# Order of work in a relational graph layer: GpSimd's low parts, the sums of x, and three small moves on ScalarE

## The diff under test

The change reorders instructions; none is added or left out.

- GpSimd, in each relation that makes an H: the four `low_w` of the next W come in one piece right behind the second `late_low`. Before, each was paired with one of the last three `late_low`, and the fourth came behind them all.
- GpSimd, once: the four `low_w` of the first late W come ahead of `x_sums`. ScalarE and VectorE take the high and low parts of x's sums all at the end of the first relation (unit 4), not spread over units 2 to 4.
- ScalarE: in the first group, the second room row is taken ahead of the first eviction of H and the load of bias 1 behind it; at the end of the first stage, A's last unit is evicted ahead of the last copy of the accumulator to its bank.

```diff
@@ gpsimd, relation
                 late_low(rnd, k, odd, 1)
-                for i in range(2, 2 + KD):
-                    low_w(rnd, k * 2 + (odd + 1), 1 - odd, i - 2)
-                    if i < NB:
-                        late_low(rnd, k, odd, i)
+                for i in range(KD):
+                    low_w(rnd, k * 2 + (odd + 1), 1 - odd, i)
+                for i in range(2, NB):
+                    late_low(rnd, k, odd, i)
@@ gpsimd, once
-                x_sums(rnd)
                 for k in range(KD):
                     low_w(rnd, 0, 0, k)
+                x_sums(rnd)
@@ scalar, first stage
                     if n == 0:
                         take_room(1)
-                        load_bias(rnd, 1)
...
+                    if n == 0:
+                        take_room(2)
                     if n == OVER_HOT:
...
                         Hb[:, n // NB, n % NB, 0, :], bank[n % NB][:, :], ACT.Copy).then_inc(h_hi, 1)
-                    if 2 * n + 2 < PAIRS:
+                    if n == 0:
+                        load_bias(rnd, 1)
+                    elif 2 * n + 2 < PAIRS:
                         take_room(2 * n + 2)
...
+                unit_out(rnd * UPR + NB - 1, NB - 1, 0)
                 take_acc(rnd, NB - 1)
-                unit_out(rnd * UPR + NB - 1, NB - 1, 0)
@@ scalar, first relation
-                    for i in ((), (), (0,), (1,), (2, 3))[j]:
+                    for i in range(4) if j == NB - 1 else ():
                         x_sum_high(rnd, i)
@@ vector, first relation
-                                for m in ((), (), (0,), (1,), (2, 3))[j]:
+                                for m in range(4) if j == NB - 1 else ():
                                     x_sum_low(rnd, m)
```

## The computation

```python
def _L0_gnn_ref(input, heads, tails, rel, W_self, b_self, W_rel, b_rel):
    h_self = input @ W_self.T + b_self                       # 625 x 512
    H_all = jnp.einsum('rod,nd->rno', W_rel, input) + b_rel[:, None, :]   # 16 x 625 x 512
    msg_to_heads = H_all[rel, tails]
    msg_to_tails = H_all[rel + R, heads]
    agg = jax.ops.segment_sum(msg_to_heads, heads, num_segments=N) \
        + jax.ops.segment_sum(msg_to_tails, tails, num_segments=N)
    return jax.nn.relu(h_self + agg)

x = _layernorm(x + _L0_gnn_ref(x, src, dst, edge_type_8, ...), axis=-1)   # 20625 edges, R = 8
```

## The kernel as it stood

| what | value |
|---|---|
| median of 3 runs | 447.73 us (447.06 to 447.82) |
| the profiled execution, its own time | 447.21 us |
| its span | 445.5 us |
| PE busy | 427.6 us, 96% |
| DVE / ACT / POOL busy | 314.7 / 212.4 / 224.5 us |
| PE L1308, steps of the late H | 216 of its matmuls in the costliest form, 34.3 us busy, 9.2 us idle before them |
| POOL L497, low parts of W | x28, 39.3 us busy, mean 1409 ns, shortest 1146 ns |
| chain that ended last | PE 83%, DVE 8%, issue 4%, POOL 2%, ACT 2% |

### One profiled run, no edit

One profiled execution on the slowest core, in us unless ns is written; L12 is line 12 of the kernel. 1 busy time (PEld: TensorE's weight loads), 2 busy tenths in 40 slices (PEclk: granted clock), 3 DMA queues, 4 the chain that ended last, 5 costly groups with the idle time before them and its releaser, 6 DMA issues.

```text
span 445.5 us, 8774 instructions
## 1 busy us (share of the span) xinstructions
PE 427.6 (96%) x2510; PEld 238.2 (53%) x2510; DVE 314.7 (71%) x706; ACT 212.4 (48%) x453; POOL 224.5 (50%) x209
## 2 busy tenths in 40 slices
PE   8999999999999999989989998998999899899995
PEld 5445555545555544546645664664566466466544
DVE  4998888988898985986577566648655774763144
ACT  6477676777776465324323512521352342144433
POOL 4156666676661002927169248627825943772500
PEclk9999999999999999999999999999999999999999
DMA  8833333143313326123121311312130140911011
GB/s 281 295 55 109 100 116 84 60 116 100 115 31 123 104 52 140 30 56 110 31 46 24 110 29 38 109 29 53 23 115 15 40 124 16 156 29 29 16 46 72
DMA packets 38037, 35.96 MB, mean 81 GB/s; under 512 B 30335, under 2 KB 30716, under 8 KB 35950
## 3 DMA queue, kind: packets, MB, share of 16 engines
q1 hardware_dynamic: 32942, 30.66, 26.7%
q10 hardware_dynamic: 2592, 4.72, 3.6%
q0 software_dynamic: 2464, 0.11, 0.5%
HBM read 27.54 MB, written 1.38 MB: 65 GB/s over the span
## 4 chain that ended last, share of the span: by engine, by line
PE 83%; DVE 8%; issue 4%; POOL 2%; ACT 2%; DVEq 1%; POOLq 0%; ACTq 0%
PE bank L1172 29%; PE bank L1332 24%; PE bank L1308 14%; DVE oh L1019 5%; PE bank L1356 5%; PE bank L1213 4%; PE bank L1193 2%; POOL whl L497 2%; PE bank L1236 2%; PE bank L1244 1%; PE bank L1182 1%; PE bank L1200 1%; DVE t L959 1%; ACT Hb L684 1%; DVE oh L1014 1%
## 5 line engine op out<-in xcount | busy, mean ns | idle before, releaser
L1332 PE MATMUL bank<-Hb 128*128 (+1 forms) x700 | 164.8, 379 | 0.0
L1172 PE MATMUL bank<-whl,XT 128*128 128x512 f16 x600 | 141.8, 379 | 0.0
L1332 PEld LDWEIGHTS bank<-Hb 128*128 128x128 f16 x700 | 68.1, 98 | 65.2
L565 POOL DMA_INDIRECT table<-code_i,table_at x76 | 75.6, 995 | 43.9 <-issue 43.9
L1019 DVE TENSOR_SCALAR oh<-iota,edges 128x210 f16<-128x210 f16 x240 | 87.2, 433 | 0.0
L1172 PEld LDWEIGHTS bank<-whl,XT 128*128 128x128 f16 x600 | 56.5, 97 | 55.4
L491 POOL TENSOR_TENSOR Hb<-t,Hb 128x512 f32 (+1 forms) x30 | 34.7, 1157 | 99.2 <-ACT Hb L684 99.2
L1014 DVE TENSOR_TENSOR oh<-iota,edges 128x768 f16<-128x768 f16 x40 | 50.6, 1266 | 39.0 <-PE bank L1213 38.9
L684 ACT ACTIVATE Hb<-t 128x512 f32 (+1 forms) x30 | 18.9, 630 | 116.3 <-DVE t L956 60.0
L1077 DVE TENSOR_TENSOR Hb<-bank,Hb 128x512 f16<-128x512 f32 x50 | 34.5, 691 | 14.3 <-ACT Hb L755 14.0
L755 ACT ACTIVATE Hb<-bank 128x512 f16<-128x512 f32 x50 | 29.8, 597 | 30.4 <-PE bank L1172 30.4
(11 more groups left out here) (112 smaller groups left out, 449.5 us busy)
## 6 DMA issues: line engine op xcount, KB each, us to landing
wf<-in_w_dram SPq DMA_DIRECT2D x16, 1024.0 KB, 4.9
bias<-in_b_dram ACTq DMA_DIRECT2D x17, 256.0 KB, 3.3
table<-code_i,table_at POOLq DMA_INDIRECT x76
wf<-in_w_dram SPq DMA_DIRECT2D x2, 512.0 KB, 7.4
acc<-in_xt_dram SPq DMA_DIRECT2D x1, 1024.0 KB, 5.7
Hb<-in_x_dram SPq DMA_DIRECT2D x1, 1024.0 KB
out_dram<-Hb SPq DMA_DIRECT2D x4, 256.0 KB
Hb<-in_xt_dram SPq DMA_DIRECT2D x3, 320.0 KB, 4.8
```

Source lines behind the costliest of these rows:

```text
L565: pool.indirect_dma_start(table, bass.IndirectOffsetOnAxis(table_at[:, j // STREAMS:j // STREAMS + 1], 0), code[:, j:j + 1], None, bounds_ ...
L1172: last = nc.tensor.matmul(dest[:, :], XT[:, k, xh, m * P:(m + 1) * P], whl[:, wslot, wh, k * D:(k + 1) * D], start=(k, xh, wh) == mm[0] an ...
L1332: last = nc.tensor.matmul(bank[nb][:, :], lhs[:, kb, nb * P:(nb + 1) * P], Hb[:, ds(slots[d], 1), kb, hl, :].rearrange("p a d -> p (a d)") ...
```

## Measured

Faster: a run takes 1.6% less time than it did.

The kernel after takes 440.34 us (median of 4 runs, 440.20 to 440.94), the kernel before beside it 447.75 us (447.06 to 447.82): 7.4 us less, a ratio of 0.984 (95% interval 0.983 to 0.985).

What follows compares the result with a forecast made beforehand. TensorE was taken to bound the kernel, busy 427.6 of 445.5 us. From 447.7 us, 5.0 was taken off for the five relations and 0 for the head, giving 442.7 us, range 440.3 to 445.6.

Steps and rivals of the forecast that it cites:

- Five relations win 4.5 to 6.5 us: Step 1 of late H in five relations: 0.9 to 1.3 us won each, since VectorE's taking of step 0 ends nearly unchanged.
- GpSimd's work is what slows VectorE there: Before step 1 of a late H: VectorE's six one-hot rows stay slow (4.24 us) because GpSimd still works then, on W's sums.
- The head: Up to step 1 of the first late H: ScalarE's moves give 0.5 and 0.6 us, swallowed there; 0, 1 us either side.
- VectorE's chain of x sums: At the first relation's end, before step 1 of the first late H: expected to hold that end at about 199.7 us.
- The way to a slower time: X sums push step 1 of the first late H back 1.5 us or more, VectorE gives nothing back: 449.2 us; slower 0.06.
- the x sums' series: First relation's end: four lows of 0.69 us with four waits of up to 0.70 us, some 5 us.

## Review

### Why the prediction was right in the large and wrong at the head

**The main cause.** The time fell because GpSimd no longer keeps W's low parts behind the late pieces of H. Before, TensorE waited 8.5 us in five relations at step 0 of a late H for the last of four low parts, which stood in GpSimd's program behind a piece of H that comes late in each relation. With the order in the relations alone changed, the kernel took 442.30 us against 447.79 before: 5.5 us of the 7.4. ScalarE's small moves alone (second room row and last unit of A taken first) took it to 445.95 us: 1.8 us. The x part alone (first low parts of W ahead of x's sums, and the sums' halves all at the first relation's end) gave 447.58 us, not told apart from before. The three sum to 7.5 us, so they hardly touch each other.

**Five relations win 4.5 to 6.5 us, not the 8.5 us of the wait: right.** The step of the prediction was that VectorE's taking of step 0, behind one-hot rows that GpSimd slows, would become the next thing that step 1 waits for. In the trace after, the wait for GpSimd is gone and new waits of 0.49 us (0.30 in the last relation) for VectorE stand at step 1. From step 1 of the first late H to that of the sixth the time fell from 190.27 to 184.79 us, by 5.5. Of the 3.0 us that did not reach the end, 2.3 stand in these five waits. Some 0.9 more stand ahead of step 3, which in three of the relations starts 9.07 to 9.12 us behind step 1 and before 8.79 to 8.81; the prediction did not have that place. (Together that is a little over 3.0, as 8.5 is itself a sum of listed waits.)

**GpSimd's work is what slows VectorE there: right, and shown.** Six one-hot rows take 4.35 us beside GpSimd's sums of W and 1.31 us when those sums are made over 16 of 256 columns, and the kernel then takes 434.66 us instead of 440.34. From step 1 of one late H to step 1 of the next it took 38.11 us before (238.13 to 276.24) and 37.03 us after (236.03 to 273.06): 1.08 us won where 0.9 to 1.3 was forecast.

**The head (the first stage up to step 1 of the first late H) wins 1.1 us, and VectorE's chain of x sums, held to end at 199.7 us, swallows it: wrong, this is the step that failed.** The term in the sum was 0 with 1 us to either side; 1.8 us was won. The step had two faults. First, the size: the two waits for ScalarE were read as worth 0.5 and 0.6 us, but from the first group of H to the last unit of the first A the new order takes 145.38 us against 146.26, 0.88 us less, and to the unit behind that 1.75 us less in all (147.40 against 149.15). Second, and worse, the end of VectorE's chain was held fixed at 199.7 us on the trace's clock. Its third set of one-hot rows in the first relation is released by TensorE, 160.50 us behind the first group of H before and 158.75 after, and from there to the end of the taking of step 0 it runs 20.76 us before and 20.72 after, so it moves with TensorE. With ScalarE's moves alone, step 1 of the first late H still waited 0.72 us for VectorE, no more than before, and all of 1.8 us reached the end. In the full change that wait is 1.46 us, and the stretch up to there is still 1.79 us shorter. The doubled wait is real, but with it a wait of 0.6 us for one-hot rows just ahead is gone; the x part alone (W's first low parts ahead of x's sums) shows the same two changes and no change of the time that can be told.

**The way to a slower time** was the x sums' series at the end of the first relation. It exists (three of the four low parts are preceded by 0.7 us each of waiting for ScalarE, and one-hot rows and the taking of step 0 stand behind them), and from the first to the end of the last it takes 4.84 us, near the 5 us forecast. It costs nothing net: the kernel took 447.58 us with it alone, and VectorE's chain was 20.72 us long against 20.76. Against the longer waits for ScalarE stand one-hot rows and a compare that take 1.6 us less in the new order (5.39 and 0.94 us against 5.91 and 2.02). The prediction had no term for that gain.

**The sum.** Forecast 442.7 us, 440.3 to 445.6; measured 440.34. The range held by 0.04 us only, and two of the four runs (440.20 and 440.23) lie below it: that it held is luck. The sum took 5.0 us for the five relations, where 5.5 was won, and 0 for the head, where 1.8 was won, outside that term's own bounds. With the two terms as measured it gives 447.7 - 5.5 - 1.8 = 440.4 us.

### What to carry to other kernels

An in-order engine that mixes work needed soon with work that becomes possible late should do first what is both ready and awaited. Price such a change by the new next waiter, not by the wait that goes: here 3.0 of 8.5 us did not reach the end, most of it as new waits for VectorE's taking of step 0. But do not hold that next waiter still on the trace's clock; follow it back to what releases it, because a chain that is released by the engine you speed up moves along with it. Here an early gain of 1.8 us then reached the end whole.

### What the runs showed of the hardware

VectorE's one-hot rows (128x210 fp16, a compare against a column) take 1.19 us for six when GpSimd is idle and 4.35 us when GpSimd subtracts fp32 tiles of 128x512 in a row, 1.27 us each with 0.18 us between; both figures are in the same trace. When GpSimd's tiles are cut to 128x32 the six take 1.31 us. The rows do not slow evenly. They go in pairs, one of up to 1.34 us and one of under 0.3 us, for each GpSimd instruction; the row that begins at 269.43 us ends at 270.77, and GpSimd's instruction beside it runs from 269.44 to 270.71. So VectorE is stopped for about a whole instruction. The other way round, the GpSimd instruction that starts while VectorE is at its 128x768 compare (267.28 us in the kernel after) lasts 1.98 us instead of 1.27.

The Trainium skill, "SBUF — State Buffer", section "Who interferes with whom", says that GpSimd and a VectorE instruction in one of its two-port modes take a shared port pair by an exclusive lock, and that the loser fully blocks. The trace agrees as far as it goes: single rows last about a whole GpSimd instruction, 1.34 us beside 1.27; which mode the rows run in, no run here shows. The same section of the Trainium skill adds that the order of issue decides who is blocked. The trace agrees: the GpSimd instruction that starts behind VectorE's compare lasts 1.98 us, and the rows that start behind GpSimd's last 1.34.

The waits that the kernel after still has in this stage come with this contention: without the long sums TensorE has no listed wait behind its start, and the time is 434.66 us. Not all of it costs time: in that kernel the six rows beside the low parts of W's quarters (line 529 before) still take 3.02 us, and TensorE does not wait. Whether the sums can be made elsewhere or at another time, so that the whole computation gains from that, was not tried.
